# Step sizes: exponentials first and logarithms into PSUM, relu and absolute value on ScalarE, gates on row halves

### What is the reference?

```python
proj = jnp.einsum('bth,eh->bte', h, inproj_w)
u, gate = (proj[..., :D], proj[..., D:])
uc = jax.lax.conv_general_dilated(u.swapaxes(1, 2), conv_w, (1,), [(K - 1, 0)], ...)
u = jax.nn.silu(uc + conv_b[None, :, None]).swapaxes(1, 2)
ssm = jnp.einsum('btd,ed->bte', u, xproj_w)
dt_r, Bm, Cm = (ssm[..., :R], ssm[..., R:R + N], ssm[..., R + N:])
dt = jax.nn.softplus(jnp.einsum('btr,dr->btd', dt_r, dtproj_w) + dtproj_b)
A = -jnp.exp(A_log)
y = selective_scan(u, dt, A, Bm, Cm, Dp)
y = y * jax.nn.silu(gate)
```

### Which lines change?

In `project`, each of the two gate matmuls of a batch takes 64 rows (upper half for one, lower half for the other) instead of 128, and the weights are laid out twice. ScalarE reads the step sizes from PSUM with relu into `steps` and with absolute value into `drive`; VectorE's add of the bias there is gone. A small Silu is placed behind the Exp of the decay. In `softplus`, ScalarE makes all exponentials and 1+e, each chunk in its own place; VectorE takes the rounding of 1+e off `steps` meanwhile. When all 1+e are there, ScalarE makes the logarithms into two PSUM buffers, and VectorE adds them. GpSimd multiplies six chunks of `drive`, VectorE the last two.

```diff
@@ -440,7 +440,9 @@
                             mm.then_inc(u_sum.sem, 1)
                             pe.wait_ge(g_done.sem, g_done.at(b - 1))
                             for h in range(2):
-                                mm = pe.matmul(g_ps[:, h, 0:T], W(f"in_g{l}", h * P, (h + 1) * P), flipped[:, b, PADL:PADL + T],
+                                r = slice(D * h, D * h + D)
+                                mm = pe.matmul(g_ps[:, h, 0:T], W(f"in_g{l}", h * P, (h + 1) * P)[r, :], flipped[r, b, PADL + h:PADL + h + T],
                                                start=True, stop=True)
                             mm.then_inc(g_sum.sem, 1)
                             if follows:
@@ -459,9 +461,18 @@
                     @block.scalar
                     def _(act):
-                        for x in (u_done, g_done):
+                        for x in (u_done, g_done, dt_done):
                             act.sem_inc(x.sem, x.buffers)
                         act.activation(decay[:, 0, :], W(f"a_log{l}"), ACT.Exp).then_inc(exps, 1)
+                        act.activation(table_primer[:, :], ident[:, 0:1], ACT.Silu)
+                        def step_sizes(b):
+                            act.wait_ge(dt_sum.sem, dt_sum.at(b))
+                            for h in range(2):
+                                act.activation(steps[:, h, b, :], dt_ps[:, h, 0:T], ACT.Relu, bias=W(f"dt_b{l}", h, h + 1))
+                                ins = act.activation(drive[:, h, b, :], dt_ps[:, h, 0:T], ACT.Abs, bias=W(f"dt_b{l}", h, h + 1))
+                            ins.then_inc(dt_done.sem, 1)
                         for b in range(0, B):
                             act.wait_ge(u_sum.sem, u_sum.at(b))
                             act.sem_inc(bearer, 1)
@@ -473,6 +484,9 @@
                             for h in range(2):
                                 ins = act.activation(gates[:, h, b, :], g_ps[:, h, 0:T], ACT.Silu)
                             ins.then_inc(g_done.sem, 1)
+                            if b > 0:
+                                step_sizes(b - 1)
+                        step_sizes(B - 1)
                     @block.sync
                     def _(sp):
@@ -484,8 +498,7 @@
                     @block.vector
                     def _(dve):
                         chain = Chain(nc, ctx, dve, f"project_chain{l}")
-                        for x in (low_done, dt_done):
-                            dve.sem_inc(x.sem, x.buffers)
+                        dve.sem_inc(low_done.sem, low_done.buffers)
                         for half in range(2):
                             ps = slice(half * D, half * D + D)
@@ -499,16 +512,8 @@
                         dve.wait_ge(exps, 1)
                         dve.tensor_scalar(decay[:, 1, :], decay[:, 0, :], -1.0, None, ALU.mult)
-                        def step_sizes(b):
-                            dve.wait_ge(dt_sum.sem, dt_sum.at(b))
-                            for h in range(2):
-                                ins = dve.tensor_scalar(steps[:, h, b, :], dt_ps[:, h, 0:T], W(f"dt_b{l}", h, h + 1), None, ALU.add)
-                            ins.then_inc(dt_done.sem, 1)
-                        def parts(b, follows):
+                        def parts(b):
                             chain.loop(b, 3)
-                            if follows:
-                                step_sizes(b - 1)
                             dve.wait_ge(low_sum.sem, low_sum.at(b))
                             dve.tensor_copy(low[:, b, :], low_ps[:, 0:T]).then_inc(low_done.sem, 1)
                             dve.wait_ge(low_done.sem, low_done.at(b))
@@ -520,54 +525,73 @@
                             dve.tensor_tensor(bc_parts[64:96, b, :], rest[64:96, :], middle[64:96, :], ALU.subtract)
                             chain.close()
-                        parts(0, False)
-                        for b in range(1, B):
-                            parts(b, True)
-                        step_sizes(B - 1)
+                        for b in range(B):
+                            parts(b)
             def softplus(l):
                 batches = B // 4
                 with ExitStack() as ctx:
-                    def flat(t):
-                        return t[:, :, :, :].rearrange("p b j d -> p (b j d)")[:, 0:2 * batches * T].rearrange("p (k b t) -> p k b t", k=2, b=batches)
-                    one_plus, logs = flat(scratch), flat(normed)
-                    log_ready = ctx.enter_context(nc.semaphore(f"log_ready{l}"))
-                    log_used = ctx.enter_context(nc.semaphore(f"log_used{l}"))
-                    abs_ready = ctx.enter_context(nc.semaphore(f"abs_ready{l}"))
+                    def slots(t, n):
+                        rest = " ".join("xyz"[0:len(t.shape) - 1])
+                        flat = t[tuple([slice(None)] * len(t.shape))].rearrange(f"p {rest} -> p ({rest})")
+                        return [flat[:, k * batches * T:(k + 1) * batches * T].rearrange("p (b t) -> p b t", b=batches) for k in range(n)]
+                    raised = slots(scratch, 2) + slots(normed, 2) + slots(flipped, 4)
+                    logs = ctx.enter_context(nc.psum_tensor(f"logs{l}", [P, 2, 2, 512], F32))
+                    def semaphore(n):
+                        return ctx.enter_context(nc.semaphore(f"{n}{l}"))
+                    exp_ready, raised_ready, lost_ready, lost_taken = semaphore("exp_ready"), semaphore("raised_ready"), semaphore("lost_ready"), semaphore("lost_taken")
+                    log_ready, steps_ready = semaphore("log_ready"), semaphore("steps_ready")
                     block = ctx.enter_context(nc.Block())
                     chunks = [(h, slice(batches * k, batches * k + batches)) for h in range(2) for k in range(4)]
+                    by_pool = 6
                     @block.scalar
                     def _(act):
-                        chain = Chain(nc, ctx, act, f"softplus_chain{l}")
+                        def exp(i):
+                            h, bs = chunks[i]
+                            act.activation(drive[:, h, bs, :], drive[:, h, bs, :], ACT.Exp, scale=-1.0).then_inc(exp_ready, 1)
+                        exp(0)
                         for i, (h, bs) in enumerate(chunks):
-                            act.wait_ge(abs_ready, i + 1)
-                            chain.link(act.activation(drive[:, h, bs, :], drive[:, h, bs, :], ACT.Exp, scale=-1.0))
-                        for i, (h, bs) in enumerate(chunks):
+                            if i + 1 < len(chunks):
+                                exp(i + 1)
+                            act.wait_ge(exp_ready, i + 1)
+                            act.activation(raised[i], drive[:, h, bs, :], ACT.Identity, bias=1.0).then_inc(raised_ready, 1)
+                        act.wait_ge(raised_ready, len(chunks))
+                        for i in range(len(chunks)):
                             if i > 1:
-                                act.wait_ge(log_used, i - 1)
-                            chain.link(act.activation(one_plus[:, i % 2, :, :], drive[:, h, bs, :], ACT.Identity, bias=1.0))
-                            act.activation(logs[:, i % 2, :, :], one_plus[:, i % 2, :, :], ACT.Ln).then_inc(log_ready, 1)
+                                act.wait_ge(steps_ready, i - 1)
+                            act.activation(logs[:, i % 2, :, 0:T], raised[i], ACT.Ln).then_inc(log_ready, 1)
                     @block.vector
                     def _(dve):
-                        chain = Chain(nc, ctx, dve, f"steps_chain{l}")
-                        for h, bs in chunks:
-                            dve.scalar_tensor_tensor(drive[:, h, bs, :], steps[:, h, bs, :], -1.0, steps[:, h, bs, :], ALU.mult, ALU.max).then_inc(abs_ready, 1)
+                        def lost(i):
+                            h, bs = chunks[i]
+                            dve.wait_ge(raised_ready, i + 1)
+                            dve.scalar_tensor_tensor(drive[:, h, bs, :], raised[i], 1.0, drive[:, h, bs, :], ALU.subtract, ALU.subtract).then_inc(lost_ready, 1)
+                        lost(0)
+                        for i, (h, bs) in enumerate(chunks):
+                            if i + 1 < len(chunks):
+                                lost(i + 1)
+                            dve.wait_ge(lost_ready, i + 1)
+                            dve.tensor_tensor(steps[:, h, bs, :], steps[:, h, bs, :], drive[:, h, bs, :], ALU.subtract).then_inc(lost_taken, 1)
+                        dve.wait_ge(lost_taken, len(chunks))
                         for i, (h, bs) in enumerate(chunks):
                             dve.wait_ge(log_ready, i + 1)
-                            chain.link(dve.scalar_tensor_tensor(one_plus[:, i % 2, :, :], one_plus[:, i % 2, :, :], 1.0, drive[:, h, bs, :], ALU.subtract, ALU.subtract))
-                            chain.link(dve.scalar_tensor_tensor(steps[:, h, bs, :], steps[:, h, bs, :], 0.0, logs[:, i % 2, :, :], ALU.max, ALU.add))
```

(11 more changed lines are left out.)

### What did one profiled run look like?

The page is one execution under the profiler, slowest core; times in us unless marked ns, Lnnn a source line. Parts: engine busy times, 40 slices in busy tenths (PEclk is TensorE's granted clock), DMA queues, the critical chain, the costliest instruction groups (busy, mean ns, idle before and its releaser), DMA issues. The chain is left out here.

```text
span 2327.3 us, 28585 instructions
## 1 busy us (share of the span) xinstructions
PE 1672.0 (72%) x10030; PEld 1064.7 (46%) x10030; DVE 1492.4 (64%) x2422; ACT 915.3 (39%) x1700; POOL 830.0 (36%) x687
## 2 busy tenths in 40 slices
PE   3727777774577775558599999962199998866378
PEld 2413444342243443435377777751044454655356
DVE  5689999947899997874444554535766665231332
ACT  3345444434445443222244334311266665330033
POOL 0059788801789885000000000010066663230004
PEclk9959999977799998669699999955599998778779
DMA  3015444400345442100000000000000000000000
GB/s 119 7 52 121 114 113 120 114 4 3 92 119 124 114 114 70 72 1 1 1 2 1 2 2 2 2 1 0 0 1 1 1 1 1 1 1 9 5 1 14
DMA packets 42835, 88.47 MB, mean 38 GB/s; under 512 B 8005, under 2 KB 25669, under 8 KB 42053
## 3 DMA queue, kind: packets, MB, share of 16 engines
q1 hardware_dynamic: 42693, 86.64, 14.4%
HBM read 84.33 MB, written 1.53 MB: 37 GB/s over the span
## 5 line engine op out<-in xcount | busy, mean ns | idle before, releaser
L734 DVE TENSOR_TENSOR_SCAN hidden<-keep,add_ps 128x746 f32<-128x746 f32 x256 | 423.8, 1693 | 4.2 <-ACT add_ps L707 2.4
L702 ACT ACTIVATE keep<-steps,decay 128x744 f32<-128x744 f32 x256 | 234.3, 916 | 240.3 <-DVE hidden L734 240.3
L661 PE MATMUL y_ps<-flipped,early_weights 128*128 128x512 f32 (+3 forms) x512 | 193.0, 500 | 65.5 <-POOL flipped L786 65.5
L786 POOL TENSOR_TENSOR flipped<-hidden,c_all 128x746 f32<-128x746 f32 x128 | 209.8, 1639 | 52.5 <-DVE hidden L734 51.6
L1465 DVE TENSOR_REDUCE f_tops<-f_s_ps 128x1 f32<-128x256 f32 (+2 forms) x384 | 135.0, 413 | 139.4 <-PE f_s_ps L1299 139.3
L1803 POOL TENSOR_SCALAR a_probs<-a_probs,a_inverse 128x373 f32<-128x373 f32 (+1 forms) x128 | 161.5, 1274 | 110.3 <-DVE a_inverse L1962 110.3
L1436 ACT ACTIVATE f_probs<-f_r_ps 128x746 f32<-128x746 f32 (+2 forms) x192 | 109.5, 581 | 192.0 <-PE f_r_ps L1358 192.0
L661 PEld LDWEIGHTS y_ps<-flipped,early_weights 128*128 128x128 f32 x512 | 87.8, 189 | 169.2 <-POOL flipped L786 129.4
L1257 POOL TENSOR_TENSOR f_answers<-f_weighted,f_present 128x192 f32<-128x192 f32 x32 | 19.0, 593 | 371.3 <-DVE f_weighted L1508 371.3
L638 PE MATMUL b_ps<-bc_parts,spread 128*128 128x373 bf16 x256 | 65.8, 341 | 110.6 <-DVEq L712 96.8
L1295 PE MATMUL f_s_ps<-f_k,f_q 64*128 64x128 f32 (+2 forms) x768 | 131.9, 425 | 0.8 <-ACT f_values L1416 0.4
(11 more groups left out here) (372 smaller groups left out, 3617.7 us busy)
## 6 DMA issues: line engine op xcount, KB each, us to landing
c_all<-bc_rows SPq DMA_DIRECT2D x128, 373.0 KB, 3.5
b_half<-bc_rows SPq DMA_DIRECT2D x128, 186.5 KB, 4.0
late_weights<-w SPq DMA_DIRECT2D x1, 4026.5 KB, 13.1
early_weights<-w SPq DMA_DIRECT2D x1, 2165.5 KB, 18.1
rows<-r SPq DMA_DIRECT2D x1, 1624.0 KB, 11.9
x_sb<-x SPq DMA_DIRECT2D x1, 1544.0 KB, 6.3
sel_f<-sel SPq DMA_DIRECT2D x1, 1024.0 KB, 13.4
a_in_line<-a_o SPq DMA_DIRECT2D x64, 11.7 KB
```

Of the source, the lines that this page charges most:

```text
L661: mm = pe.matmul(y_ps[:, h * wide + lo:h * wide + hi], ident, seen[u % 8][:, lo:hi], start=False, stop=(n == NS - 1), skip_group_check=True)
L702: act.activation(both(keep[u % 2])[:, :, 1:T], of_pair(steps, h, c)[:, :, 1:T], ACT.Exp, scale=decay[:, 1, h * NS + n:h * NS + n + 1]).the ...
L734: dve.tensor_tensor_scan(hidden[u % 2], keep[u % 2], add_ps[:, h * wide:(h + 1) * wide], 0.0, ALU.mult, ALU.add)\
L786: pool.tensor_tensor(seen[u % 8], hidden[u % 2], c_all[(u // 2) % 2], ALU.mult).then_inc(seen_ready.sem, 1)
```

### What were the times without the change?

| | before |
|---|---|
| median of three runs (lowest to highest) | 2323.97 us (2317.07 to 2328.43) |
| the profiled execution's own time | 2329.38 us |
| its span | 2327.3 us |
| TensorE matmul busy | 1672.0 us (72%) |
| VectorE busy | 1492.4 us (64%) |
| ScalarE busy | 915.3 us (39%) |
| GpSimd busy | 830.0 us (36%) |
| softplus block of the first layer, first ScalarE instruction to the end of the last GpSimd product | 106.08 to 151.55 us |

### What was predicted before the run?

VectorE and GpSimd were taken to pace softplus, TensorE the projection. Savings of 25 us in softplus, 7 in gates and 2.6 from Silu's load, less 0.3 for each last step sizes, made about 34 us: 2290 us, range 2279 to 2303.

### Faster or slower?

The edit saved 1.5% of the run time.

The kernel after takes 2289.62 us (median of four runs, 2282.89 to 2293.22) against 2323.52 us before in the same comparison. The ratio is 0.9852, with a 95% interval of 0.9819 to 0.9886: about 34 us less.

A forecast was written before the change was run, and what follows sets the result against it.

The forecast's parts named there:

- Softplus was forecast to end about 33 us in: Softplus block: the last products end near 33 us, 12.5 us less a layer, 25 us in two.
- The mis-sized term: Softplus block: VectorE's 16 passes before the adds take about 0.97 us each, ending about 19.4 us in.
- The adds from PSUM would not stretch beside GpSimd: Softplus block: eight VectorE adds reading PSUM stay at about 0.98 us each beside GpSimd, reaching 27.3 us.
- GpSimd's and VectorE's last products would hold each other up: End of softplus: GpSimd's six products at 1.76 us and VectorE's two may hinder each other, ending near 33 us.
- Gates on row halves would save 0.45 us a pair: Projection: gate matmul pairs on 64 rows save 0.45 us each, 7 us in 16 pairs.
- Silu's table load would leave the path: Projection: the 1.28 us Silu table load moves into earlier idle time, saving 2.6 us in two layers.
- The last step sizes would cost 0.3 us each: End of each projection: the last step sizes cost perhaps 0.3 us each.
- The way to slower: Projection: 32 Silu table loads, 41 us; softplus: adds stretch to 2.38 us, 23 us; about 2353 us; chance of slower 0.02.

### Why was the prediction right in its sum, and where two terms were off?

The forecast was 2290 us, 34 us less; 2289.62 us was measured. Its mechanism held, and two sizes in it missed in opposite directions.

**The main cause is the softplus block, 14.9 us shorter in each of the two layers (46.2 to 31.3 us), 29.8 of about 34 us.** The first layer's block splits into the head up to VectorE's first correction (the pass that takes back the rounding of 1+e), VectorE's chain of 24 passes, and the tail of products behind it; each number is a difference of two starts or ends in a timeline. The three kernels in the middle differ from the kernel before, or from the kernel after, only in what is named:

| kernel | head | VectorE's passes | tail | sum |
|---|---|---|---|---|
| before | 11.15 | 32.48 | 1.84 | 45.47 us |
| before, logarithms in PSUM | 11.12 | 25.70 | 1.84 | 38.66 us |
| after, logarithms in SBUF | 3.58 | 30.49 | 1.70 | 35.77 us |
| after, all exponentials first | 7.86 | 20.82 | 5.62 | 34.30 us |
| after | 3.57 | 21.41 | 5.61 | 30.59 us |

The lines of the kernel before on which this rests, from the head's second table load to the first middle step beside a GpSimd product:

```profile
115.08 1.28 ACT L554 ACT_TABLE_LOAD   x1
...
117.23 0.94 DVE L563 SCALAR_TENSOR_TENSOR scratch<-scratch,drive 128x746 f32<-128x746 f32 x1 [4.25 <-ACT normed L554]
...
118.20 0.94 DVE L564 SCALAR_TENSOR_TENSOR steps<-steps,normed 128x746 f32<-128x746 f32 x1
119.17 0.94 DVE L565 TENSOR_TENSOR steps<-steps,scratch 128x746 f32<-128x746 f32 x1
120.02 0.93 DVE L563 SCALAR_TENSOR_TENSOR scratch<-scratch,drive 128x746 f32<-128x746 f32 x1
...
120.19 2.39 POOL L571 TENSOR_TENSOR drive<-steps,conv_in 128x746 f32<-128x746 f32 x1 [119.76 <-DVE steps L565]
120.99 2.38 DVE L564 SCALAR_TENSOR_TENSOR steps<-steps,normed 128x746 f32<-128x746 f32 x1
```

The passes lost 11.1 us, the head 7.6, and the tail gave 3.8 back. The passes' gain is for the most part contention between VectorE and GpSimd: before, seven middle steps (the pass that adds the logarithm) took 2.38 us beside a GpSimd product instead of 0.94, which is 10.1 us. The block gains less from PSUM than that, as the contention moves in part to other passes. Putting the logarithms in PSUM, and nothing else, took 6.8 us off the old block; putting them back into SBUF in the new kernel added 5.2 us. In both cases the same passes ran in the same order. The rest of the softplus edits, with the logarithms still in SBUF, took the block from 45.47 to 35.77 us. So PSUM is worth 5 to 7 of the 14.9 us, and the new order and division of the passes the other 8 to 10.

The Trainium skill, page "SBUF — State Buffer", section "Who interferes with whom", says that a VectorE instruction with two SBUF inputs contends with a GpSimd instruction that reads SBUF, and calls the contention an exclusive lock. The traces agree: eight adds take 7.16 us with one operand in PSUM and 16.25 us with both in SBUF, and in the lines above, the middle step began 0.80 us into GpSimd's product and ended only 0.79 us behind that product's end.

The largest piece of the new order is the head: ScalarE's 1+e now follows each exponential, so VectorE can start after two exponentials and one 1+e. With all exponentials put first again, the head grew by 4.3 us and the block by 3.7. Of the other 3.3 us of the head, 2.2 are the table load and the logarithm that stood between the first 1+e and the first correction. Another 1.0 us is in the eight exponentials, 6.82 us where each waited for VectorE's |x| and for the exponential before it, and 5.82 us with all of them put first in the new kernel. These two are read from the timelines; no run took them alone. Nor did one take apart the 2.0 us that the passes lost with the logarithms in SBUF (32.48 to 30.49): 16 of the 24 now run before GpSimd's first product, and none of those 16 waits for its direct predecessor.

Step by step:

- *Softplus was forecast to end about 33 us in, 12.5 us earlier.* It ended after 30.6 us. The mis-sized term is a VectorE pass: 0.97 us was taken, the distance in the old chain between a pass and the next one that waits for it. In the new order none of the 16 corrections and subtractions waits for its direct predecessor, and they took 14.25 us to the first add, 0.89 each with the first ones waiting for ScalarE, 0.85 from start to start in the steady part. The adds took 0.90 us instead of 0.98.
- *The adds from PSUM would not stretch beside GpSimd.* They did not, and the run with the logarithms in SBUF shows that they otherwise would.
- *GpSimd's and VectorE's last products would hold each other up, and cost about 5.7 us of tail.* The tail was 5.6 us; VectorE's two products took 4.08 us, and 1.77 where GpSimd was already done.
- *Gates on row halves would save 0.45 us a pair, 7 us.* This term was mis-sized. The row that it was taken from, 0.66 us where 0.93 would be the share of a full pair, gives 0.41 of 1.42 us rather than 0.45. The pair itself gave 0.42 us, but going from 128 rows to 64 and back cost 0.09 and 0.11 us on the steps to either side, so the period fell only from 6.27 to 6.04 us, about 3.5 us in all. With the gates alone back on all rows the period was 6.26 us. The Trainium skill, page "TensorEngine Tiling (Array Packing)", section "Key Properties", says that changing the tiling mode drains TensorE. The trace fits that: the weight load for the 64-row pair and the one behind the pair wait 0.53 us and start together with their matmuls, where before they started 0.31 us ahead of them.
- *Silu's table load would leave the path, 1.3 us a layer.* It moved under the first u matmuls, and the first Silu follows its sums at once. From the first batch's u to the second's took 7.04 us in the first layer and 7.63 in the second, where it took 8.81 before; the first batch's smaller gate pair is in that.
- *The last step sizes would cost 0.3 us each.* From the last low-rank product to the softplus block are 6.06 us instead of 5.69, so 0.37 us.
- *The way to slower: relu and absolute value drive out Silu's table, and the adds stretch.* Neither came: there is no table load between the batches.

The two misses nearly cancel: 2.4 us more gained in each softplus block, 3.5 us less in all from the gates. That the median met the forecast so closely is partly luck, since executions of one kernel differ by more than 10 us.

### What carries over to other kernels?

Where VectorE and GpSimd run side by side, look for VectorE rows that are over twice as long beside a GpSimd row as alone; moving one of VectorE's operands to PSUM took such a step from 2.38 to 0.93 us. Then look at what meets the product next: with only the logarithms moved, the following step went from 0.94 to 1.41 us, and at the end of the new block VectorE's own products still met GpSimd's. When a chain of passes sets a block's end, let its first input be made first, and order the passes so that none waits for its direct predecessor; the first of these was tested alone here, the second is read from the distances of the passes.

### What was not expected of the hardware?

VectorE's passes of 0.93 us start 0.85 us apart when nothing between them waits, against 0.97 us with a wait on the direct predecessor. The old block shows both: 117.23 to 118.20 and 118.20 to 119.17 with the wait, 119.17 to 120.02 without. Two of a chunk's three passes waited there, so an estimate from these distances is 16 times 0.12, about 1.9 us a block. Two 64-row matmuls between 128-row ones save 0.42 us themselves, and the two changes of row count take 0.20 us of it back. The stretch behind the mixer, which no edit here touches, took 1408.4 us in the profile of the kernel before at a granted clock of 0.860 over the span, and 1398.7 us in the kernel with all exponentials first at 0.867. TensorE was busy there for 1055.8 and 1046.4 us, the other engines for the same time to within half a microsecond. That difference between executions is as large as most single effects of this study.
